# Attention with post-norm: the rows are normalized by ScalarE with a scale and a shift column instead of by VectorE

**Profile.** One profiled execution on the slowest core, in us unless ns is written; L12 is line 12 of the kernel. 1 busy time (PEld: TensorE's weight loads), 2 busy tenths in 40 slices (PEclk: granted clock), 3 DMA queues, 4 the chain that ended last, 5 costly groups with the idle time before them and its releaser, 6 DMA issues.

```text
span 1761.9 us, 23417 instructions
## 1 busy us (share of the span) xinstructions
PE 1736.9 (99%) x8018; PEld 1448.2 (82%) x8018; DVE 1280.0 (73%) x2346; ACT 501.4 (28%) x839; POOL 570.3 (32%) x587
## 2 busy tenths in 40 slices
PE   8999999999999999899999999999999999999998
PEld 7888888888888888688888888888888888888886
DVE  6777868687777968479966677677766776777674
ACT  4333323233333323255312222222222222221221
POOL 3645555463645555263220112011201120112110
PEclk9999999999999999899999999999999999999999
DMA  7534252433524252478011111111110212021201
GB/s 254 168 102 137 95 174 94 143 131 107 165 97 140 93 183 84 148 234 302 23 52 49 48 48 71 50 46 57 62 67 28 71 48 71 24 71 48 71 0 48
DMA packets 97473, 171.98 MB, mean 98 GB/s; under 512 B 7074, under 2 KB 23714, under 8 KB 96932
## 3 DMA queue, kind: packets, MB, share of 16 engines
q1 hardware_dynamic: 96868, 170.56, 28.8%
q10 hardware_dynamic: 576, 1.05, 0.2%
HBM read 121.25 MB, written 50.34 MB: 97 GB/s over the span
## 4 chain that ended last, share of the span: by engine, by line
PE 91%; DVE 5%; DMA 2%; issue 1%; ACT 1%; POOL 0%; SPq 0%; DVEq 0%; POOLq 0%
PE psum L491 37%; PE psum L1048 26%; PE psum L1062 26%; PE psum L526 2%; DMA v_rows<-v 1%; DVE c_sum L829 1%; DVE v L790 1%; DVE c_sum L825 1%; DVE diag_junk L796 0%; DMA stage<-w1T_in 0%; DVE neg_max L820 0%; DVE rows L842 0%; DVE bn L846 0%; PE psum L599 0%; DVE psum L818 0%
## 5 line engine op out<-in xcount | busy, mean ns | idle before, releaser
L1062 PE MATMUL psum<-w2t,hid_hi 128*128 128x512 f32 x1024 | 398.5, 389 | 0.9 <-DVE hid_lo L1182 0.9
L1048 PE MATMUL psum<-x1T_hi,weights 128*128 128x512 f32 x1024 | 398.9, 390 | 0.0
L1048 PE MATMUL psum<-x1T_lo,weights 128*128 128x512 f32 x1024 | 398.4, 389 | 0.0
L1062 PE MATMUL psum<-w2t,hid_lo 128*128 128x512 f32 x1024 | 398.4, 389 | 0.0
L1100 ACT ACTIVATE hid<-psum,b_col 128x512 f32<-128x512 f32 x256 | 176.6, 690 | 707.0 <-PE psum L1048 707.0
L1180 DVE CAST hid_hi<-hid 128x512 fp32r<-128x512 f32 x240 | 115.9, 483 | 239.2 <-ACT hid L1100 238.4
L1062 PEld LDWEIGHTS psum<-w2t,hid_hi 128*128 128x128 f32 x1024 | 192.0, 188 | 41.5 <-issue 1.5
L1062 PEld LDWEIGHTS psum<-w2t,hid_lo 128*128 128x128 f32 x1024 | 192.4, 188 | 40.0
L1048 PEld LDWEIGHTS psum<-x1T_hi,weights 128*128 128x128 f32 x1024 | 192.2, 188 | 40.1 <-DVE weights L255 0.4
L1048 PEld LDWEIGHTS psum<-x1T_lo,weights 128*128 128x128 f32 x1024 | 192.1, 188 | 39.8
L1131 POOL TENSOR_TENSOR var_eps<-mean_var,pool_const 128x1 f32<-128x1 f32 x64 | 22.3, 348 | 564.9 <-DVE mean_var L1196 564.9
(11 more groups left out here) (101 smaller groups left out, 2743.6 us busy)
## 6 DMA issues: line engine op xcount, KB each, us to landing
stage<-xT_in SPq DMA_DIRECT2D x32, 512.0 KB, 4.8
rows<-x_in SPq DMA_DIRECT2D x64, 256.0 KB, 3.0
v_rows<-v SPq DMA_DIRECT2D x64, 256.0 KB, 2.0
v_prev<-v_rows SPq DMA_DIRECT2D x64, 256.0 KB, 2.6
v_next<-v_rows SPq DMA_DIRECT2D x64, 256.0 KB, 3.0
x_scratch<-rows SPq DMA_DIRECT2D x64, 256.0 KB, 2.1
stage<-x_scratch SPq DMA_DIRECT2D x16, 1024.0 KB, 5.6
out<-stage SPq DMA_DIRECT2D x15, 1024.0 KB, 4.3
```

Of the source, the lines that this page charges most:

```text
L1048: mm = pe.matmul(main_ps[f % 2], w1t[:, d, f * P:(f + 1) * P], part[:, u, d, :], start=(d == 0 and part is x1T_hi), stop=(d == KD - 1 and ...
L1062: mm = pe.matmul(out_ps[t], part[:, f % 4, t * P:(t + 1) * P], w2t[:, f, :], start=(f == 0 and part is hid_hi), stop=(f == KF - 1 and part ...
```

**Timings so far.**

- median of three: 1763.04 us (1762.9 to 1763.06)
- profiled execution: 1763.74 us, span 1761.9 us
- TensorE busy (matmul): 1736.9 us, 99%
- VectorE busy: 1280.0 us, 73%
- GpSimd busy: 570.3 us, 32%
- ScalarE busy: 501.4 us, 28%
- chain that ended last: PE 91%, DVE 5%, DMA 2%, issue 1%, ACT 1%

**Computes.**

```python
def _layernorm(x, axis=-1, eps=1e-05):
    m = jnp.mean(x, axis=axis, keepdims=True)
    v = jnp.var(x, axis=axis, keepdims=True)
    return (x - m) / jnp.sqrt(v + eps)

# attention
qkv = x @ W_qkv + b_qkv
q, k, v = jnp.split(qkv, 3, axis=-1)
scores = jnp.einsum('bid,bjd->bij', q, k) * (1.0 / np.sqrt(d))
scores = jnp.where(mask, scores, -jnp.inf)          # causal
A = jax.nn.softmax(scores, axis=-1)
C = w0 * v_prev + w1 * v + w2 * v_next              # rows of v, shifted by one
out = jnp.einsum('bij,bjc->bic', A, C)
out = out - diagA[:, :, None] * (w2 * v_next)
# the two layers
x = _layernorm(x + attention(x, ...), axis=-1)
x = _layernorm(x + ffn(x, ...), axis=-1)            # ternary weights, gelu
```

**Patch.** Tiles 0 to 7 of batches 0 to 6, and tiles 0 to 5 of the last, are normalized by ScalarE as `rstd * rows + shift`. GpSimd makes `shift = 0 - mean * rstd` in two operations behind `rstd`. In ScalarE's stream the pass for tile `it - 3` stands ahead of the exponential of tile `it`; those of the last two tiles stand behind the rounding of the next batch's input. VectorE keeps the last two tiles of the last batch, and waits there for the tile before.

```diff
     def normalize_rows(dve, b, i):
         dve.wait_ge(rstd_ready, b * NT + i + 1)
+        dve.wait_ge(x1_ready, b * NT + i)
         dve.tensor_scalar(rows[:, i % 4, :], rows[:, i % 4, :], mean_var[:, i, 0:1], rstd[:, i:i + 1],
                           ALU.subtract, ALU.mult).then_inc(x1_ready, 1)
...
@@ ScalarE, batch
                     if it >= 1:
                         probs_hi(b, it - 1)
                         scale_diag(b, it - 1)
+                    if it >= 3:
+                        normalize(b, it - 3)
 
                     act.wait_ge(max_ready, b * NT + it + 1)
...
                 probs_hi(b, NT - 1)
                 scale_diag(b, NT - 1)
+                normalize(b, NT - 3)
...
                     for c in range(NXC):
                         split_x(b + 1, c)
+                    normalize(b, NT - 2)
+                    normalize(b, NT - 1)
+
+            def normalize(b, i):
+                act.wait_ge(shift_ready, b * NT + i + 1)
+                act.activation(rows[:, i % 4, :], rows[:, i % 4, :], ACT.Identity, scale=rstd[:, i:i + 1],
+                               bias=shift[:, i:i + 1]).then_inc(x1_ready, 1)
...
@@ GpSimd, inv_std
                 pool.tensor_tensor(rstd[:, i:i + 1], var_eps[:, i:i + 1], pool_const[:, 1:2], ALU.pow).then_inc(
                     rstd_ready, 1)
+                pool.wait_ge(rstd_ready, b * NT + i + 1)
+                pool.tensor_tensor(shift[:, i:i + 1], mean_var[:, i, 0:1], rstd[:, i:i + 1], ALU.mult).then_inc(
+                    shift_done, 1)
+                pool.wait_ge(shift_done, b * NT + i + 1)
+                pool.tensor_tensor(shift[:, i:i + 1], zero_col[:], shift[:, i:i + 1], ALU.subtract).then_inc(
+                    shift_ready, 1)
...
+            pool.memset(zero_col[:], 0.0).then_inc(consts_set, 1)
...
@@ VectorE
-            def normalize(b, i):
-                normalize_rows(dve, b, i)
...
                     if it in (2, 3):
                         residual(b, it - 2)
-                    if it >= 3:
-                        normalize(b, it - 3)
                     if it in C_AT:
                         c_add(b, it)
...
                 row_scales(b, NT - 1)
                 probs_low(b, NT - 1)
-                normalize(b, NT - 3)
...
                 else:
-                    normalize(b, NT - 2)
-                    normalize(b, NT - 1)
                     for i in range(LEAD):
                         v_out(b + 1, i)
```

More of the change, by code:

```diff
@@ L142, in build @@
     rstd = sb(ctx, "rstd", [NT])
+    shift = sb(ctx, "shift", [NT])
+    zero_col = sb(ctx, "zero_col", [1])
     wait_cell = sb(ctx, "wait_cell", [1])
@@ L321, in attention @@
         x1_stored = sems("x1_stored", 4)
+        shift_done = sem("shift_done")
+        shift_ready = sem("shift_ready")
         xT_view = xT.rearrange("b (k p) s -> b p k s", p=P)
@@ L460, in _ @@
                 sp.dma_start(wqT_raw[:, c, :], wqT[c * P:(c + 1) * P, :]).then_inc(q_loaded[c], 16)
-            sp.wait_ge(consts_set, 3)
+            sp.wait_ge(consts_set, 4)
             for row in (0, S + 1):
@@ L760, in _ @@
             pool.memset(zero_row[:], 0.0).then_inc(consts_set, 1)
-            pool.wait_ge(consts_set, 3)
+            pool.wait_ge(consts_set, 4)
             pool.wait_ge(u_loaded, 32)
```

**After the run.** The kernel needs nearly the same time, 0.38% more.

The changed kernel took 1769.61 us (median of 8 executions, 1766.53 to 1771.56), the kernel before in the same series 1762.62 us (1761.62 to 1763.06): ratio 1.0038, 95% interval 1.0027 to 1.0049. That is 7.0 us slower, outside the range of the prediction.

A forecast was written before the change was run, and what follows sets the result against it. The prediction took TensorE to set the pace in attention, so VectorE's saved time stays off the path. Its terms, -1.0 + 0.9 us, summed to about zero: 1763.0 us, range 1760.2 to 1766.5 us.

The forecast's parts named there:

- TensorE sets the pace and the time taken off VectorE buys nothing: Attention batches: TensorE busy 96.68 of 97 us; some 60 to 90 us leave VectorE, almost all off the path.
- The added passes of ScalarE and operations of GpSimd fit into free time: Whole kernel: ScalarE gets 62 passes, about 45 us; GpSimd 124 operations of about 0.6 us; none is full.
- The shift will be there by the time ScalarE reaches its pass: Inside a batch: ScalarE's pass falls ahead of the exponential, where it idled 1.48 us; the shift should be ready.
- The way in which it might come out slower: Late iterations: ScalarE waits for the shift, 0.5 us in three iterations of eight batches, +12 us, 1775 us; slower: chance 0.13.
- At the turn of the batch the last tile is stored later and holds up the value tile: Turn into the last batch: SyncE's later store delays the value tile, the weight stream comes 0.5 to 1.3 us later.
- TensorE's seven short waits for value tiles, 1.5 us in all, come back: TensorE's short waits before the values tiles: at most 1.5 us regained; -1.0 us in the sum.

**Why the prediction was wrong.**

The prediction was no change, 1763.0 us with a range up to 1766.5 us; the kernel took 1769.6 us against 1762.6 us. The main cause: the moved work stands in streams that are worked in order, ahead of work on TensorE's path, and it came late there. ScalarE's pass ahead of one exponential in the last batch waited for its shift and cost 4.2 us; SyncE's store of a batch's last row tile, which now comes later, stands ahead of the store of the next batch's first value tile and cost 0.55 us at each of six turns from batch to batch. With two operations put earlier in their queues, the first shift of the last batch in GpSimd's and the first value tile's store in SyncE's, and all moved work left where the change put it, the kernel took 1760.8 us, 0.9994 of the kernel before (0.9985 to 1.0003).

- *TensorE sets the pace and the time taken off VectorE buys nothing.* Right. Between 540 and 637 us VectorE went from 75.2 to 67.4 us busy, and TensorE stayed at 96 of 97 us. The size was off without consequence: 60 to 90 us were forecast from one long normalization of 1.55 us, and VectorE gave up 52.0 us, as the mean of all was 1.03 us.
- *The added passes of ScalarE and operations of GpSimd fit into free time.* Right that they fit. For ScalarE 45 us were forecast and its busy time grew by 45.2 us, with some luck: a pass takes 0.81 us and not the 0.73 of the forecast, 50.0 us for the 62, and a part of it overlaps with its neighbours. For GpSimd 124 operations of 0.6 us were forecast, 74 us; there are 128, as it makes a shift for the last two tiles too, they take 0.25 us each at the mean and 0.19 at best, and GpSimd's busy time grew by 38.8 us. Neither engine's total mattered: with both orders mended the same work costs nothing.
- *The shift will be there by the time ScalarE reaches its pass.* This step failed. It was read from one iteration in the middle of attention, and was taken for all. In the last batch the shifted value rows come late, as the value tile that they are read back from is stored behind the weight stream; GpSimd, in order, stood on them for 4.4 us before it made the shift. The trace of before already had a 3.3 us wait of GpSimd there; it cost nothing because only VectorE's normalization hung on it, behind the row maximum. ScalarE then waited 3.8 us ahead of the exponential. Making that one shift ahead of the late rows took the kernel to 1765.4 us, and ScalarE's wait, TensorE's 2.3 us gap and the 3.4 us at half clock behind it were gone.
- *The way in which it might come out slower was named:* ScalarE waiting for the shift ahead of the exponential, priced at 12 us by 0.5 us in three iterations of each batch. The mechanism was right; it struck once, where ScalarE waited 3.8 us and the kernel lost 4.2 us, and not in each batch. It was given as a rival, and the sum held nothing for it.
- *At the turn of the batch the last tile is stored later and holds up the value tile: 0.5 to 1.3 us, once, in the last batch.* The delay was right: the value tile is stored 0.6 us later against its batch. The term was mis-sized: 0.9 us stood in the sum, charged only where the weight stream hangs on it. The other six turns have a chain of their own, over the shifted rows, GpSimd's taps and VectorE's addition to the low half of y, and they cost 3.3 us (2.2 us in another execution with the same turns). With the value tile stored first, that cost went and the kernel took 1764.7 us; with the last two tiles of each batch given back to VectorE, it went too, 1765.3 us. In the last batch, where I expected the cost, the gap behind the weight stream was 8.0 us instead of 8.6.
- *TensorE's seven short waits for value tiles, 1.5 us in all, come back.* They did not: 1.4 us in seven waits after. They stand in the middle of a batch, where no normalization was ahead of VectorE's value tile in the kernel before: in batch 3, ahead of that value tile, VectorE waits 0.69 us for ScalarE's rounding of `c_sum`, before and after alike.

**What to carry to other kernels.**

When work moves to an engine with room, the sum of its busy time decides little; ask for each place in its in-order stream what the moved operation waits for, and what stands behind it, in the worst iteration and not in a typical one. The producer's stream is part of that question: an operation of 0.2 us is late by 4 us if it is queued behind a late transfer. A wait that costs nothing before the change, like GpSimd's on the shifted rows, is the first place to look, as a change of engine may tie the critical engine to it.

**What the runs showed of the hardware.**

A small stall of TensorE can cost nearly twice its length: behind the gap of 2.3 us the granted clock was 0.50 for 3.4 us, another 1.7 us. And VectorE's addition of two SBUF tiles of 128x512 took 0.69 us alone and 1.57 us beside GpSimd's two-input operation, so a change of phase between the two engines can more than double an operation; it cost time only where the addition also began late. The Trainium skill, "SBUF — State Buffer", section "Who interferes with whom", says that a VectorE instruction with two SBUF inputs contends with a GpSimd instruction that reads SBUF; the trace agrees, by these two durations.
